# A graph network's scatter, relational scores and first layer: four sum tables instead of eight, scores laid out head first, layer 0 projected before the tables are built

### What is the reference?

```python
# five times: attention over the edges that enter a node
alpha = jnp.sum(q[dst] * k[src], axis=-1) / jnp.sqrt(jnp.float32(HD))
ex = jnp.exp(alpha - amax[dst])
msg = v[src] * (ex / (denom[dst] + 1e-16))[:, :, None]
out = jax.ops.segment_sum(msg, dst, num_segments=n).reshape(n, H * HD) + x @ Ws + bs
# relational layer: scores by edge type
cat = jnp.concatenate([x_rel[edge_types, src], x_rel[edge_types, dst]], axis=-1)
alpha = jnp.sum(cat * attn[edge_types], axis=-1)
alpha = jnp.where(alpha > 0, alpha, NEG_SLOPE * alpha)
...
# weighted scatter: rows gathered by destination, summed by source
h = node_features @ weight
msg = edge_val[:, None] * h[edge_col]
out = jax.ops.segment_sum(msg, edge_row, num_segments=N)
```

### What was edited?

Setup is split. A short block of constants loads the features and indices; layer 0 is taken out of the loop over layers and runs its projection next. The table block comes after it: VectorE builds one quad a step instead of one group, the remaining setup (segment flags) moves into it, and GpSimd issues the first 64 gathers of layer 0 beside it. The zeroing moves to ScalarE's queue in the first plain edge block. There are four sum tables; tile j of every quad adds to table j, after tile j of the quad before has landed. In the relational layer the destination scores are stored head first, so that the twelve parts of a head lie side by side; the addition of the source part and the leak, each once a quad before, are done once a group.

```diff
+SUMS = 4
...
-    sum_tab = [nc.dram_tensor(f"sum_tab{k}", [NPAD + P, D], f32).ap() for k in range(8)]
+    sum_tab = [nc.dram_tensor(f"sum_tab{k}", [NPAD + P, D], f32).ap() for k in range(SUMS)]
...
+        def constants():
...
+                    @block.sync
+                    def _(sp):
+                        sp.dma_start(xT[:, :], xT_in).then_inc(there, 16)
+                        sp.dma_start(src_all[:, :], src_c).then_inc(there, 16)
+                        sp.dma_start(base_i[:, :], first_row).then_inc(there, 16)
+                        sp.wait_ge(there, 48)
...
-        def one_hot_tables():
+        def tables(kv):
...
+                    @block.gpsimd
+                    def _(pool):
+                        for g in range(2):
+                            gather_group(pool, "c_", 0, g, g, kv_tab, src_all, kv)
...
-                            v.tensor_tensor(s8[:, g % 2, :, :], iota_row[:, :].unsqueeze(1).to_broadcast([P, TG, P]),
-                                            rel[:, g * TG:(g + 1) * TG].unsqueeze(2).to_broadcast([P, TG, P]),
-                                            ALU.is_equal, saturate=False).then_inc(built, 1)
+                            for q in range(QG):
+                                t = g * TG + 4 * q
+                                v.tensor_tensor(s8[:, g % 2, 4 * q:4 * q + 4, :], iota_row[:, :].unsqueeze(1).to_broadcast([P, 4, P]),
+                                                rel[:, t:t + 4].unsqueeze(2).to_broadcast([P, 4, P]),
+                                                ALU.is_equal, saturate=False).then_inc(built, 1)
...
-        def gather_all(pool, group):
-            for g in range(GROUPS):
+        def gather_all(pool, group, since=0):
+            for g in range(since, GROUPS):
                 group(g, g % 2)
...
-            pQ = [pb(f"pQ{i}", [P, 4, 3, R * H]) for i in range(4)]
+            pQ = [pb(f"pQ{i}", [P, 4, H, 3 * R]) for i in range(4)]
...
-                        v.tensor_reduce(al[:, :, :], picked[:, :, :, :].rearrange("p t k (c h) -> p t h (k c)", h=H), AX.X,
-                                        ALU.add).then_inc(sem(tag + "al"), 1)
...
+                    def pick(g, q, par):
+                        dve.wait_ge(sem(tag + "prod"), quad(g, q) + 1)
+                        v.tensor_reduce(sm["alpha"][:, par, :, 4 * q:4 * q + 4].rearrange("p h t -> p t h"),
+                                        picked[:, :, :, :], AX.X, ALU.add).then_inc(sem(tag + "al"), 1)
+
+                    def leak(g, par):
+                        for q in range(QG):
+                            rows_there(dve, CONVS, halved(g, par), par, q)
+                        dve.wait_ge(sem(tag + "al"), quad(g, QG))
+                        al = sm["alpha"][:, par, :, :]
+                        v.tensor_tensor(al, al, rows[:, par * TG:(par + 1) * TG, D:D + H].rearrange("p t h -> p h t"), ALU.add
+                                        ).then_inc(sem(tag + "whole"), 1)
+                        dve.wait_ge(sem(tag + "whole"), g + 1)
+                        v.scalar_tensor_tensor(out=al, in0=al, scalar=0.2, in1=al, op0=ALU.mult,
+                                               op1=ALU.max).then_inc(sem(tag + "alpha"), QG)
...
-                            score(g, q, par)
-                            leak(g, q, par)
+                        if scored(g) and q == QG - 1:
+                            leak(g, par)
...
+                if tag == "g1_":
+                    @block.scalar
+                    def _(act):
+                        for tab in sum_tab:
...
-                                sum_tab[q % 2 * 4 + j], bass.IndirectOffsetOnAxis(ap=idx[:, t:t + 1], axis=0),
...
+                    for n in range(GROUPS * QG):
+                        pool.wait_ge(sem(tag + "y_out"), n + 1)
+                        pool.wait_ge(sem(tag + "idx"), n + 1)
+                        for j in range(4):
+                            k, t = j % SUMS, 4 * (n % QG) + j
+                            if 4 * n + j >= SUMS:
+                                pool.wait_ge(sem(f"{tag}added{k}"), 16 * ((4 * n + j) // SUMS))
+                            nc.gpsimd.indirect_dma_start(
+                                sum_tab[k], bass.IndirectOffsetOnAxis(ap=idx[:, t:t + 1], axis=0),
+                                ys[:, t, :], None, compute_op=ALU.add).then_inc(sem(f"{tag}added{k}"), 16)
...
-                                for k in range(8):
+                                for k in range(SUMS):
...
-        one_hot_tables()
-        with nc.Fori(0, CONVS - 1) as l:
-            conv_layer(l, "conv")
+        constants()
+        conv_layer(0, "conv", "conv0", first=True)
+        with nc.Fori(1, CONVS - 1) as l:
+            conv_layer(l, "conv", "conv")
```

More of the change, by code:

```diff
@@ L122, in gnn_kernel @@
         rowrB = gsb("rowrB", [R, GROUPS * H * (TG + 1)], bf16)
[L125 to L213, removed]
-                        for h in range(H):
[L215 to L218, removed]
@@ L221, in one_hot_tables, with _ @@
-        def one_hot_tables():
+        def constants():
+            with ExitStack() as part:
+                sb = maker(part, nc.sbuf_tensor, "_k")
+                v = nc.vector
+                iota_i, part_i = sb("iota_i", [P, P], i32), sb("part_i", [P, P], i32)
+                part_f = sb("part_f", [P, P])
+                there, iota_done, ch = sem("k_in"), sem("k_iota"), sem("k_chain")
+                with nc.Block() as block:
+                    @block.sync
[6 more added lines that the diff above has]
+                    def _(pool):
+                        nc.gpsimd.iota(iota_i[:, :], pattern=[[1, P]], base=0, channel_multiplier=0)
+                        nc.gpsimd.iota(part_i[:, :], pattern=[[0, P]], base=0,
+                                       channel_multiplier=1).then_inc(iota_done, 1)
+                    @block.vector
+                    def _(dve):
+                        v.memset(zero[:, :], 0.0)
+                        v.memset(ones[:, :], 1.0)
+                        v.memset(mean_w[:, :], 1.0 / D)
+                        v.memset(eps_col[:, :], EPS)
+                        dve.wait_ge(iota_done, 1)
+                        v.tensor_copy(iota_row[:, :], iota_i[:, :])
+                        v.tensor_copy(part_f[:, :], part_i[:, :]).then_inc(ch, 1)
+                        dve.wait_ge(ch, 1)
+                        v.tensor_tensor(ident[:, :], iota_row[:, :], part_f[:, :], ALU.is_equal)
+                        for h in range(H):
+                            v.tensor_scalar(head_sel[:, h * HD:(h + 1) * HD], part_f[:, 0:HD], float(h * TG),
+                                            None, ALU.is_equal)
@@ L225, in one_hot_tables @@
                 v = nc.vector
+                dst_ci, first_b = sb("dst_ci", [P, T], i32), sb("first_b", [P, T], i32)
+                dst_f, first_f = sb("dst_f", [P, T]), sb("first_f", [P, T])
+                seg_i, seg_f = sb("seg_i", [P, 3, GROUPS * P], i32), sb("seg_f", [P, 3, GROUPS * P])
+                edge_i, edge_f = sb("edge_i", [R, 4, T], i32), sb("edge_f", [R, 4, T])
                 ident8 = sb("ident8", [P, P], f8)
@@ L231, in one_hot_tables, with _, link, blocks @@
                 st_out, s_out = [sem("o_st_out0"), sem("o_st_out1")], [sem("o_s_out0"), sem("o_s_out1")]
+                dst_in, seg_in, ch = sem("o_dst_in"), sem("o_seg_in"), sem("o_chain")
                 with nc.Block() as block:
+                    @block.gpsimd
+                    def _(pool):
+                        for g in range(2):
+                            gather_group(pool, "c_", 0, g, g, kv_tab, src_all, kv)
                     @block.vector
                     def _(dve):
+                        n = [0]
+                        def link(ins):
+                            n[0] += 1
+                            ins.then_inc(ch, 1)
+                            dve.wait_ge(ch, n[0])
+                        def blocks(t, n):
+                            return t.rearrange("p (g e) -> p g e", e=n)
                         v.tensor_copy(ident8[:, :], ident[:, :], saturate=False)
+                        dve.wait_ge(dst_in, 32)
+                        v.tensor_copy(dst_f[:, :], dst_ci[:, :])
+                        link(v.tensor_copy(first_f[:, :], first_b[:, :]))
+                        link(v.tensor_tensor(rel[:, :], dst_f[:, :], first_f[:, :], ALU.subtract))
                         for g in range(GROUPS):
@@ new lines, in _ @@
+                        fours = first_f[0:1, :].rearrange("p (n j) -> p n j", j=4)
+                        v.tensor_tensor(off_i[:, :].rearrange("p (n j) -> p n j", j=4), fours,
+                                        fours[:, :, 0:1].to_broadcast([1, T // 4, 4]), ALU.subtract)
+                        v.memset(rowrF[:, :], NEG)
+                        link(v.memset(rowrB[:, :], NEG))
+                        dve.wait_ge(seg_in, 16 * (3 * H + 4))
```

(158 more changed lines are left out.)

### What did one profiled run look like?

The page is one execution under the profiler, slowest core; times in us unless marked ns, Lnnn a source line. Parts: engine busy times, 40 slices in busy tenths (PEclk is TensorE's granted clock), DMA queues, the critical chain, the costliest instruction groups (busy, mean ns, idle before and its releaser), DMA issues. The chain is left out here.

```text
span 6399.0 us, 89877 instructions
## 1 busy us (share of the span) xinstructions
PE 3841.5 (60%) x18940; PEld 3122.8 (49%) x18941; DVE 3430.5 (54%) x9637; ACT 1622.5 (25%) x3734; POOL 3902.0 (61%) x3751
## 2 busy tenths in 40 slices
PE   3576656665767566658886566664443444555554
PEld 2466445544665465536663465653333333444443
DVE  5566556654665466646654777744334434544441
ACT  3243324332333143325453222220000000211110
POOL 0777267735774577547751655607775776488882
PEclk9677767776777677768886555555555555655557
DMA  7666266626662656356644333201111111566654
GB/s 235 198 177 181 62 204 181 179 69 195 178 178 86 178 175 179 105 163 181 176 117 109 73 68 69 61 16 52 52 52 46 52 52 43 111 106 105 107 88 112
DMA packets 793860, 763.52 MB, mean 119 GB/s; under 512 B 173985, under 2 KB 668722, under 8 KB 793138
## 3 DMA queue, kind: packets, MB, share of 16 engines
q0 software_dynamic: 199680, 383.63, 24.5%
q1 hardware_dynamic: 548338, 353.77, 19.1%
q10 hardware_dynamic: 45504, 22.55, 1.3%
HBM read 660.61 MB, written 98.87 MB: 119 GB/s over the span
## 5 line engine op out<-in xcount | busy, mean ns | idle before, releaser
L599 POOL DMA_INDIRECT kvconv<-kv_tab,src_all x1664 | 1629.5, 979 | 1035.3 <-POOLq L632 529.2
L599 POOL DMA_INDIRECT rowsg_<-h_tab,src_all x832 | 793.6, 954 | 457.6 <-issue 252.9
L1807 POOL DMA_INDIRECT sum_tab<-ysw_,idxw_ x416 | 650.3, 1563 | 140.5 <-issue 120.7
L599 POOL DMA_INDIRECT rows_r<-rel_tab,idx_r x416 | 417.5, 1004 | 422.5 <-POOLq L1097 161.0
L599 POOL DMA_INDIRECT kvlast<-kv_tab,src_all x416 | 410.3, 986 | 241.3 <-issue 122.5
L817 ACT ACTIVATE Sconv<-s8conv 128x512 f32<-128x512 fp8e4 x416 | 261.0, 627 | 387.6 <-PE pA1conv L779 273.2
L877 DVE TENSOR_TENSOR msgconv<-kvconv,sm_attEconv 128x512 f32<-128x512 f32 x416 | 285.9, 687 | 123.1 <-PE pA0conv L779 58.0
L779 PEld LDWEIGHTS pA0conv<-Sconv,msgconv 128*128 128x128 f32 x1664 | 302.9, 256 | 13.8
L779 PE MATMUL pA0conv<-Sconv,msgconv 128*128 128x128 f32 x1664 | 301.5, 342 | 0.0
L779 PEld LDWEIGHTS pA1conv<-Sconv,msgconv 128*128 128x128 f32 x1664 | 291.3, 247 | 17.1
L893 DVE TENSOR_REDUCE sm_alphaconv<-prodbconv 128x16 f32<-128x512 f32 x416 | 283.0, 680 | 2.4 <-DVE sm_exconv L455 0.6
(11 more groups left out here) (668 smaller groups left out, 9547.9 us busy)
## 6 DMA issues: line engine op xcount, KB each, us to landing
qwinconv<-q_tab SPq DMA_DIRECT2D x1664, 64.0 KB
st8conv<-st_tab SPq DMA_DIRECT2D x52, 512.0 KB
kvconv<-kv_tab,src_all POOLq DMA_INDIRECT x1664
s8conv<-s_tab SPq DMA_DIRECT2D x52, 512.0 KB
qwinlast<-q_tab SPq DMA_DIRECT2D x416, 64.0 KB
hwinw_<-h_tab SPq DMA_DIRECT2D x416, 64.0 KB
srcbw_<-in_src_row SPq DMA_DIRECT2D x104, 256.0 KB
sum_tab<-zero ACTq DMA_DIRECT2D x56, 256.0 KB, 3.7
```

What stands on the lines that cost most here:

```text
L599: nc.gpsimd.indirect_dma_start(rows[:, par * TG + t, :], None, tab, bass.IndirectOffsetOnAxis(ap=idx[:, g * TG + t:g * TG + t + 1], axis=0 ...
L1807: nc.gpsimd.indirect_dma_start(sum_tab[q % 2 * 4 + j], bass.IndirectOffsetOnAxis(ap=idx[:, t:t + 1], axis=0), ys[:, t, :], None, compute_o ...
```

### How fast was the old version?

| what | value |
|---|---|
| time, median of 3 | 6402.66 us (6401.93 to 6410.21) |
| profiled execution | 6401.28 us, span 6399.0 us |
| busy, share of the span | PE 60%, VectorE (DVE) 54%, ScalarE (ACT) 25%, GpSimd (POOL) 61% |
| table block, first store to last | 75 to 134 us; its 13 VectorE steps 56.8 us, ScalarE's 104 copies 52.3 us |
| projection of layer 0 | about 134 to 168 us |
| edge block of layer 0, 168 to 700 us | POOL busy 404 us of 532, PE 356, VectorE 319 |
| relational edges, 3600 to 4200 us | VectorE busy 436 us of 600, PE 398, POOL 332; TensorE's granted clock 0.50 to 0.53 |
| scatter block, 5500 to 6290 us | POOL busy 650 us of 790, PE 408, VectorE 363 |
| last stage, 6290 to 6399 us | PE busy 78 us of 109 |
| load of the node features, issue to landing | 7.2 us |

### Faster or slower?

The edit saved 1.5% of the run time.

The changed kernel takes 6305.12 us (6300.51 to 6312.24), beside 6404.36 us for the kernel before: a ratio of 0.9845, 95% interval 0.9828 to 0.9862, or 99 us less. The kernel is faster, clear of the spread of the runs. The forecast was 6285 us with a range of 6240 to 6335. The profiled execution took 6312.24 us (span 6310.4), 88.6 us less than the profiled one before.

| stretch | before, us | after, us | difference |
|---|---|---|---|
| start to node stage of layer 0 | 742.0 | 689.6 | -52.4 |
| node stage of layer 0 to first relational gather | 2736.6 | 2739.5 | +2.9 |
| first relational gather to first plain gather | 829.1 | 818.5 | -10.6 |
| first plain gather to first addition | 1197.4 | 1197.5 | +0.1 |
| first to last addition | 775.4 | 775.5 | +0.1 |

A forecast was written before the change was run, and what follows sets the result against it. GpSimd's gathers were taken to pace layer 0's edge block, VectorE to be busiest in the relational layer, and issue to bound the scatter. Savings of 58 + 30 + 33 - 3 = 118 us gave 6285 us, range 6240 to 6335.

The forecast's parts named there:

- The start: Layer 0's start and edge block: edge block starts near 137 us, GpSimd waits some 55 us there; 33 + 25, about 58 us saved.
- The merge: Summing the tables after the scatter: half the matmuls and half the bytes save about 33 us.
- The relational scores: Relational layer, VectorE busiest: less addition, leak and reduce work, 55 us less 10 for group steps; 30 counted.
- The scatter: Scatter block with four tables: stays bound by issue, additions land in about 3.6 us, within 5.9; 0 counted.
- The strongest rival: Scatter: dependent additions land in about 8 us, quads stall over 2 us, 208 in all; about 6490 us; chance slower 0.03.
- The zeroing in its new place: Zeroing the sum tables beside the first plain gathers: costs perhaps 3 us.
- The sum: Whole kernel: 58 + 30 + 33 - 3 = 118 us saved, so 6285 us.

### Why was the prediction right, and where a term was off?

**The main cause.** The changed kernel is 99 us faster for two reasons above all. GpSimd, which sets the pace of layer 0's edge block, begins its gathers at 41.5 us instead of 170.0, and layer 0's node stage begins 52 us earlier; and the last stage lost 29 us of reading and summing tables. The start's part is shown by two changes made alone: with only the zeroing of the eight sum tables moved, the kernel before took 6370.15 us, 28 less; and the changed kernel without the 64 gathers beside the table steps took 6314.71 us, 20 more. The merge's part is shown by eight tables put back alone: 30 us more. The relational scores gave 7 to 12.

The traces divide the start more closely. The first start in each row below is where layer 0's node stage begins: in the kernel before, with the zeroing alone moved, in the changed kernel without the early gathers, and in the changed kernel (the last three on one chip):

```profile
L1032 PE MATMUL ns_p0conv<-xT,wconv x24: 592/630/697, 742.0 to 2714.3; 128*128 128x512 f32 x24
...
L1022 PE MATMUL ns_p0conv<-xT,wconv x24: 592/630/697, 716.0 to 2691.2; 128*128 128x512 f32 x24
...
L1025 PE MATMUL ns_p0conv<-xT,wconv x24: 592/592/697, 704.3 to 2658.8; 128*128 128x512 f32 x24
...
L1030 PE MATMUL ns_p0conv<-xT,wconv x24: 592/592/697, 688.0 to 2645.9; 128*128 128x512 f32 x24
```

So about 26 us are the zeroing, whose issue had held the end of setup, 16 the early gathers, and 12 the rest of the new start: the short block of constants, the projection ahead of the tables, table steps of one quad and the later flags, which were not tried apart. These are good to a few us: four profiles with the whole new start begin this stage between 684.7 and 689.6 us.

**The start: forecast 58, measured 52.4.** The step said that GpSimd sets the pace of the edge block, that the block would start near 137 us, and that GpSimd would wait there some 55 us for messages, so only part of its 80 us of gathers in hand would count. The mechanism was right. The block started at 139.2 us, and the 65th gather came at 193.4 us, 54 us later; before it came at 251.3. That is 58 us, as forecast, but to the microsecond only by chance: the block started 31 us earlier than before, where 33 were counted, and 27 us were saved in it, where 25 were. Over the next 351 gathers 5.4 us were given back, and the last starts 52.5 us earlier than before. This was not more waiting: the 351 gathers themselves took 347.8 us of GpSimd instead of 342.3. Why, no run shows. It also was not seen that the gathers slow the table steps. Without them the table block ended 7.2 us earlier. With them VectorE waited 8.24 us for the store of its first tables, without them 2.57; in the ten microseconds after 60 us VectorE worked 4.94 us instead of 10.00, and the DMA share stood at 1.00 instead of 0.40. The Trainium skill, in "DMA: Bandwidth & Descriptors" under "Issuing engines are not separate DMA queues", says that transfers started by different engines end up on the same 16 DMA engines and interleave. By that rule work laid beside other transfers is not free; this case's trace agrees, with the 7.2 us.

**The relational scores: forecast 30, measured 10.6 in the profile.** This is the term that was most mis-sized. The saving in busy time was seen nearly right: VectorE's reduce fell to 348 ns (0.3 us was expected), and its work in the relational edges by 40 us. The step that failed was to count over half of it because VectorE was the busiest engine of the layer. The layer is not one stretch with one bound. Each group of 54 to 56 us has a stretch of 19.65 us that TensorE fills (busy 19.64 of 19.64 us in a group before, 19.43 of 19.65 in one after) and in which VectorE, busy for 8.5 to 10.8 us, waits for it; this stretch is as long after as before, so less VectorE work there only makes its wait longer. In the other, of about 35 us, softmax steps pass between VectorE and TensorE in turn. Over twelve groups the stretches that TensorE fills add up to 229.8 us before and after, the others to 417.6 and 410.9. In the group looked at, addition and leak stood in VectorE's own wait for TensorE. VectorE's timeline before:

```profile
3710.25 0.40 DVE L317 TENSOR_TENSOR_SCAN sm_B_r<-sm_keep_r,sm_Lc_r 128x128 f32<-128x128 bf16 x1
3710.56 0.15 DVE L1441 TENSOR_TENSOR al_r<-al_r,rows_r 128x16 f32<-128x16 f32 x1
3710.75 0.19 DVE L1447 SCALAR_TENSOR_TENSOR sm_alpha_r<-al_r 128x16 f32<-128x16 f32 x1
3712.18 0.28 DVE L425 COPY sm_sumF_r<-pM_r 4x128 f32<-4x128 f32 x1 [1.25 <-PE pM_r L468]
```

and the same place after:

```profile
3654.71 0.40 DVE L314 TENSOR_TENSOR_SCAN sm_B_r<-sm_keep_r,sm_Lc_r 128x128 f32<-128x128 bf16 x1
3656.64 0.28 DVE L422 COPY sm_sumF_r<-pM_r 4x128 f32<-4x128 f32 x1 [1.53 <-PE pM_r L465]
```

From the start of the scan to the copy it is 1.93 us in both. The two instructions are gone, and the wait for TensorE is 0.28 us longer. With the old scores put back alone in the changed kernel, VectorE works 40 us more, and the time rises by 12 us, the profiled stretch by 6.8.

**The scatter: forecast 0, measured 0.1.** A table is used again after three other issues instead of seven, and the additions that have to wait for one another land in 3.4 us (median), within the 5.9 us that GpSimd needs for those issues. The strongest rival, additions that land in 8 us, did not come about. The landing is not fixed, though: in a second profiled execution of the same kernel the median was 5.0 us and the longest 5.9, and still no wait was over 0.3 us. The Trainium skill, in "DMA: Bandwidth & Descriptors" under "Rules for kernel authors", says that an accumulating DMA has to wait for the semaphore of an earlier one on the same bytes; the waits are there in the trace, none over 0.3 us.

**The merge: forecast 33, measured 28.7.** The step took 24.4 us of matmuls for three blocks, 57 for seven, halved them and added a little for half the bytes. The size came out nearly right, the parts did not. In the chain of waits that ends the kernel stand the matmuls of only four of the seven blocks; the others run while tables are read. These four took 31.9 us before and 18.5 after, the reads ahead of them 34.7 and 23.6, and issues and small gaps 9.1 and 4.6. So the matmuls gave 13 us and not 28, the reads 11 and the fewer issues 4. Two links of the chain before, each a read and a block:

```profile
6313.60 8.28 DMA partsw_<-sum_tab
6321.92 7.43 PE ns_p2w_ L1983 x64
...
6330.98 8.14 DMA partsw_<-sum_tab
6339.16 7.42 PE ns_p1w_ L1983 x64
```

and two after:

```profile
6243.03 5.66 DMA partsw_<-sum_tab
6248.74 3.85 PE ns_p2w_ L1981 x32
...
6253.10 5.76 DMA partsw_<-sum_tab
6258.91 3.85 PE ns_p1w_ L1981 x32
```

**The zeroing in its new place: forecast +3, measured 0.** The plain stretch took 1197.5 us with four tables zeroed beside it, 1197.4 before, and 1197.1 with eight.

**The sum: forecast 118, measured 99, and 88.6 in the profiled executions.** By the profile the start was counted too high by 6 us, the relational scores by 19 and the merge by 4; the 3 us for the zeroing were not lost, but 3 were in the layers after the first, for which no run shows a cause.

What stays open: the parts measured alone (28, 20, 12 and 30 us) add up to 90 us, the whole to 99 and 103. Each ratio has an interval of about 9 us either way, so their times don't tell the rest from noise; the traces put it at the 12 us or so of the new start that no run tried alone.

### What carries over to other kernels?

Find the instruction that opens the pacing engine's first work and list what it waits for; here two waits, an issue loop that held a block's end and a table stage that needed nothing from the pacing engine, were worth more than the 40 us of work taken from the busiest engine of the relational layer. Before a saving on the busiest engine is counted, look at one group in the timeline: what it saves inside its own wait for another engine, or in a stretch that another engine fills, does not reach the end; here 7 to 12 of the 40 did. Work put ahead of its block counts only until the buffers are full and the engine has to wait for the first of them to be freed: 64 gathers, 80 us of issue, brought 16 us in the trace and 20 in the time.

### What was not expected of the hardware?

In the relational layer TensorE's granted clock stayed at 0.50, the lower of its two levels (1.2 GHz), also in the stretches of 19.65 us that its matmuls filled. The reduce of 192 elements to 16 took 490 ns when the elements of a sum were four apart in memory and 348 ns when they lay side by side (the order of the results changed with it). Zeroing eight tables of 1.9 MB each beside the plain gathers did not slow them: 1197.1 us against 1197.4.
